# A six-round loop written out in the vector, scalar and tensor engines' programs of a graph layer

**Profiler page.** The page is one execution under the profiler, slowest core; times in us unless marked ns, Lnnn a source line. Parts: engine busy times, 40 slices in busy tenths (PEclk is TensorE's granted clock), DMA queues, the critical chain, the costliest instruction groups (busy, mean ns, idle before and its releaser), DMA issues.

```text
span 1855.5 us, 34787 instructions
## 1 busy us (share of the span) xinstructions
PE 1721.0 (93%) x8524; PEld 1428.4 (77%) x8524; DVE 1670.5 (90%) x4729; ACT 1297.6 (70%) x2195; POOL 1077.5 (58%) x1209
## 2 busy tenths in 40 slices
PE   4799999999999999999999999999999999999964
PEld 3688888877878787887878788787878778788743
DVE  4789999989989898998989899998989899899965
ACT  2587777767767677776777777776767678677732
POOL 0467667766767676666666666666667642222242
PEclk9899999999999999999999999999999999999987
DMA  4388778887878787777878788787877877677541
GB/s 140 94 265 254 255 250 241 243 236 232 251 219 236 236 242 229 237 233 238 243 222 251 223 247 248 216 252 207 254 226 233 237 246 244 211 249 246 204 143 60
DMA packets 151049, 417.30 MB, mean 225 GB/s; under 512 B 48227, under 2 KB 48852, under 8 KB 150894
## 3 DMA queue, kind: packets, MB, share of 16 engines
q1 hardware_dynamic: 102126, 312.24, 54.0%
q0 software_dynamic: 48768, 103.63, 20.9%
HBM read 186.59 MB, written 233.42 MB: 226 GB/s over the span
## 4 chain that ended last, share of the span: by engine, by line
PE 76%; DVE 12%; issue 8%; ACT 2%; DMA 1%; DVEq 1%; SPq 0%; POOLq 0%; ACTq 0%
PE pR L1109 9%; PE pT L1165 9%; PE pR L1110 9%; PE pR L1113 9%; PE pL L1109 7%; PE pL L1110 7%; PE pL L1113 7%; PE pA L1193 5%; PE pA L1109 4%; PE pA L1110 4%; PE pA L1113 4%; DVE z_T_lo L660 2%; DVE y_rows L645 2%; DVE xst_bn L656 1%; DVE z_src L761 1%
## 5 line engine op out<-in xcount | busy, mean ns | idle before, releaser
L459 POOL DMA_INDIRECT dense_edges<-rec_stage x504 | 606.2, 1203 | 206.8 <-issue 115.6
L960 ACT ACTIVATE z_rows<-x_rows,xst_rs_nm 128x511 f32<-128x511 f32 x392 | 296.8, 805 | 132.2 <-DVE xst_rs_nm L627 132.2
L1109 PE MATMUL pR<-ws_hi,z_T_hi 128*128 128x512 f32 x784 | 323.1, 412 | 0.0
L1109 PE MATMUL pL<-ws_hi,z_T_hi 128*128 128x512 f32 x784 | 318.2, 406 | 0.0
L1110 PE MATMUL pR<-ws_lo,z_T_hi 128*128 128x512 f32 x784 | 310.3, 396 | 0.0
L656 DVE BATCH_NORM_STATS2 xst_bn<-x_rows 128x6 f32<-128x512 f32 x392 | 264.3, 674 | 51.0 <-issue 51.0
L1110 PE MATMUL pL<-ws_lo,z_T_hi 128*128 128x512 f32 x784 | 309.8, 395 | 0.0
L960 ACT ACTIVATE out_rows<-y_rows,yst_rs_nm 128x512 f32<-128x512 f32 x392 | 296.3, 805 | 0.0
L651 DVE BATCH_NORM_STATS2 yst_bn<-y_rows 128x6 f32<-128x512 f32 x392 | 270.1, 689 | 6.8
L976 ACT ACTIVATE z_T_hi<-pT 128x1024 fp32r<-128x1024 f32 x196 | 201.2, 1026 | 101.4 <-PE pT L1165 93.8
L471 POOL DMA_INDIRECT dst_rows<-in_x,edge_idx x102 | 102.7, 1007 | 265.4 <-DVE ya_rows L781 251.8
(11 more groups left out here) (137 smaller groups left out, 3274.2 us busy)
## 6 DMA issues: line engine op xcount, KB each, us to landing
pass_b_sums<-sums SPq DMA_DIRECT2D x196, 514.0 KB
x_rows<-in_x SPq DMA_DIRECT2D x196, 512.0 KB, 4.9
result<-out_rows SPq DMA_DIRECT2D x196, 512.0 KB
dense_edges<-rec_stage POOLq DMA_INDIRECT x504
edge_idx<-dense_edges SPq DMA_DIRECT2D x102, 1.5 KB
src_rows<-in_x,edge_idx POOLq DMA_INDIRECT x102, 5.7
dst_rows<-in_x,edge_idx POOLq DMA_INDIRECT x102, 3.9
dst_sums<-pass_b_sums,edge_idx POOLq DMA_INDIRECT x102, 4.2
```

What stands on the lines that cost most here:

```text
L459: pool.indirect_dma_start(out=dense[:, :], out_offset=bass.IndirectOffsetOnAxis(ap=STG[:, u, j, 3:4], axis=0), in_=STG[:, u, j, 0:3], in_o ...
L960: return a.activation(to, rows, ACT.Identity, bias=st[4][:, slot, t:t + 1], scale=st[3][:, slot, t:t + 1])
L1109: m_.matmul(bank, chunk(hi, k), w_hi[:, k, :], start=start and k == 0, stop=False)
```

**Old kernel.**

| what | value |
|---|---|
| median of 3 runs | 1858.78 us (1857.04 to 1859.94) |
| profiled execution | 1857.18 us, its span 1855.5 us |
| TensorE matmul busy | 1721.0 us, 93% of the span |
| VectorE busy | 1670.5 us, 90% |
| ScalarE busy | 1297.6 us, 70% |
| GpSimd busy | 1077.5 us, 58% |
| mean granted TensorE clock | 0.968 |
| instructions in the span | 34787 |
| transfers of instructions | 1.11 MB and 0.33 MB, in 135 and 20 packets |

**Computes.**

```python
h = layer_norm(x, gamma, beta)
summed = segment_sum(h[src], dst, num_segments=n)
mean = summed / maximum(cnt, 1.0)[:, None]
out = relu(mean @ W_l.T + b_l + h @ W_r.T)
result = _layernorm(x + (out + x))
```

**Patch.** The three engines' programs have no loop any more: every round is built with its number known, so that slots, addresses and semaphore values are constants. The operations of a round and their order stay.

```diff
-FIRST, LOOP_FROM, LOOP_TO = -3, 16, 94
+FIRST = -3
...
     def times(self, m, k):
 
-        if self.reg is None:
-            return m * self.at + k
-        return self.reg * (m * self.per) + (m * self.at + k)
+        return m * self.at + k
...
     def turn(self, n, m=1, k=0):
 
-        if self.reg is None:
-            return m * (self.at // n) + k
-        return self.reg * (m * (self.per // n)) + (m * (self.at // n) + k)
-
-
-def run_rounds(eng, last, body):
-
-
-    loops = max(LOOP_TO - LOOP_FROM, 0) // BODY
-    for at in range(FIRST, LOOP_FROM):
-        body(at, None)
-    with eng.Fori(0, loops) as reg:
-        for u in range(BODY):
-            body(LOOP_FROM + u, reg)
-    for at in range(LOOP_FROM + BODY * loops, last):
-        body(at, None)
+        return m * (self.at // n) + k
...
             def fast():
-                run_rounds(dve, LAST, one_round)
+                for q in range(FIRST, LAST):
+                    one_round(q)
...
             def fast():
-                run_rounds(act, LAST, one_round)
+                for q in range(FIRST, LAST):
+                    one_round(q)
...
             def fast():
-                run_rounds(pe, LAST, one_round)
+                for q in range(FIRST, LAST):
+                    one_round(q)
```

More of the change, by code:

```diff
@@ L40, with __init__ @@
 MARGIN = 320
-FIRST, LOOP_FROM, LOOP_TO = -3, 16, 94
+FIRST = -3
 class Step:
-    def __init__(self, at, total, per, reg=None):
-        self.at, self.total, self.per, self.reg = at, total, per, reg
+    def __init__(self, at, total):
+        self.at, self.total = at, total
     def plus(self, k):
-        return Step(self.at + k, self.total, self.per, self.reg)
+        return Step(self.at + k, self.total)
     def exists(self):
-        return self.reg is not None or 0 <= self.at < self.total
+        return 0 <= self.at < self.total
     def times(self, m, k):
-        if self.reg is None:
-            return m * self.at + k
-        return self.reg * (m * self.per) + (m * self.at + k)
+        return m * self.at + k
     def slot(self, n):
-        assert self.per % n == 0
         return self.at % n
     def turn(self, n, m=1, k=0):
-        if self.reg is None:
-            return m * (self.at // n) + k
-        return self.reg * (m * (self.per // n)) + (m * (self.at // n) + k)
-def run_rounds(eng, last, body):
-    loops = max(LOOP_TO - LOOP_FROM, 0) // BODY
-    for at in range(FIRST, LOOP_FROM):
-        body(at, None)
-    with eng.Fori(0, loops) as reg:
-        for u in range(BODY):
-            body(LOOP_FROM + u, reg)
-    for at in range(LOOP_FROM + BODY * loops, last):
-        body(at, None)
+        return m * (self.at // n) + k
 def gnn_kernel(nc, x, src, dst, w_l, b_l, w_r, gamma, beta, out):
@@ L256, in node_rows, with steps_of, window_of @@
         def node_rows(dram, s):
[L258 to L262, removed]
+            base = min(s.at * GROUP, N - GROUP)
+            rows = dram[base:base + GROUP, :]
             return rows.rearrange("(p t) d -> p t d", t=PAIR)
         def window_rows(w):
[L267 to L275, removed]
+            return dense[w.at * STRIDE:w.at * STRIDE + WINDOW, :]
+        def steps_of(q):
+            return [Step(2 * q + h, NG) for h in range(2)]
+        def window_of(q, lag):
+            return Step(q - lag, NW)
         def rows_stored(eng, stores, w):
-            need = Step(ready_step(w.at) if w.reg is None else 2 * w.at + 8, NG, 2 * BODY, w.reg)
+            need = Step(ready_step(w.at), NG)
             for d in range(len(stores)):
@@ L378, in one_round @@
             def one_round(q):
-                for h, s in enumerate(steps_of(q, None)):
-                    if h == 0 and window_of(q, None, 4).exists():
-                        a_load(window_of(q, None, 4))
+                for h, s in enumerate(steps_of(q)):
+                    if h == 0 and window_of(q, 4).exists():
+                        a_load(window_of(q, 4))
                     if s.plus(-1).exists():
@@ L496, in one_round @@
             def one_round(q):
-                first, second = steps_of(q, None)
+                first, second = steps_of(q)
                 if first.exists():
                     copied_stats(first)
-                if window_of(q, None, 5).exists():
-                    gather_window(window_of(q, None, 5))
+                if window_of(q, 5).exists():
+                    gather_window(window_of(q, 5))
                 if second.exists():
@@ L504, in one_round @@
                 scatter(q)
-                if window_of(q, None, 8).exists():
-                    scatter_out(window_of(q, None, 8))
+                if window_of(q, 8).exists():
+                    scatter_out(window_of(q, 8))
             def fast():
@@ L790, in window_y_aggr, with one_round @@
                 v.bn_aggr(ya[1][:, w.slot(2), :], ya[0][:, w.slot(2), :]).then_inc(a_yvar, 1)
-            def one_round(q, reg):
-                w5, w6, w7, w8 = (window_of(q, reg, lag) for lag in (5, 6, 7, 8))
+            def one_round(q):
+                w5, w6, w7, w8 = (window_of(q, lag) for lag in (5, 6, 7, 8))
                 def sources_scaled():
@@ L837, in window_ends @@
                         window_y_aggr(w7)
-                first, second = steps_of(q, reg)
+                first, second = steps_of(q)
                 step_b(first, None, sources_scaled, None, selected, None, counts_inverted)
@@ L1027, in window_out, with one_round @@
                              scale=ya[3][:, i:i + 1]).then_inc(a_out, 1)
-            def one_round(q, reg):
-                w5, w6, w8 = (window_of(q, reg, lag) for lag in (5, 6, 8))
+            def one_round(q):
+                w5, w6, w8 = (window_of(q, lag) for lag in (5, 6, 8))
                 def nothing():
@@ L1169, in step_b @@
                 n = s.plus(1)
-                if s.reg is None and s.at == -1:
+                if s.at == -1:
                     pe.wait_ge(s_wlo, 2 * KC)
@@ L1207, in dst_columns, with one_round @@
                 m_.transpose(PU[:, 0:LANES], DB[:, :], ident[:, :]).then_inc(a_D, 1)
-            def one_round(q, reg):
-                w5, w6 = window_of(q, reg, 5), window_of(q, reg, 6)
-                first, second = steps_of(q, reg)
+            def one_round(q):
+                w5, w6 = window_of(q, 5), window_of(q, 6)
+                first, second = steps_of(q)
                 step_b(first)
```

**Predicted.** VectorE was taken to set the woven stage's pace, its loop's back edge the largest pause; 80 rounds at 16.83 us take 1346.4 us instead of 1416.62 us, 70.2 us less, giving 1788.5 us, range 1779 to 1799 us.

**Effect.** The kernel now needs 3.4% less time.

| | before | after |
|---|---|---|
| median | 1857.91 us (4 runs, 1856.78 to 1859.94) | 1795.01 us (4 runs, 1792.26 to 1796.26) |
| span of the profiled execution | 1855.5 us | 1794.5 us |
| mean granted TensorE clock | 0.968 | 0.981 |
| TensorE idle in the 80 rounds around the old loop | 52.3 us | 2.5 us |

The changed kernel takes 0.9658 of the time before (95% interval 0.9642 to 0.9675), 62.9 us less.

The account below looks back on a forecast made before the run.

Parts of the forecast that it names:

- 80 rounds as a whole: From z_src at 295.78 us to z_src at 1712.40 us, around the loop: 1416.62 us before, with pauses, slower clock, register arithmetic.
- The period without the loop: Woven stage, loop removed: VectorE's 16.83 us a round should be the period, not TensorE's 16.71 us.
- TensorE's 16.71 us: Woven stage: TensorE alone needs 100.26 us for six rounds, 16.71 each; at that period the gain would be 79.8 us.
- 80 rounds times 16.83 us: Rounds around the old loop: 1346.4 us in place of 1416.62 us, 70.2 us less, all on the path.
- The few microseconds that the prediction allowed for: Rounds without the loop: small waits between two nearly equal engines would take some microseconds off the gain.
- the fear of slow supply: Three long programs supplied too slowly: 2 us pause in each of 78 rounds, about 1945 us; chance of slower 0.02.

**Why the prediction was right, and 6.5 us short.**

**The main cause.** VectorE's jump back at the end of six rounds (an edge of its loop) held it for about 4.2 us, twelve times, on the path of every round, and the change took these pauses out. With VectorE's rounds alone written out, and the other two engines still looping, the kernel took 1793.61 us, 0.9655 of before; the whole change gave 0.9658. With the other two written out and VectorE looping it took 1858.04 us, 0.9996 of before. Loops of TensorE and ScalarE cost nothing that can be measured here.

**It is the pause, by the edge and by the distance.** With twelve rounds in the body and five edges in place of twelve the time fell by 31.9 us, 4.6 us for each edge that went, and the five pauses kept their length (3.97 to 4.89 us). Twelve jumps over two instructions paused VectorE for 0.4 us each and left the time at 0.9684 of before. With VectorE alone written out, 103 blocks of instructions came on the queue that serves it and others, where it was 135; at 128 instructions to a block its fewer instructions account for 7.5 of the 32, and the other 24.5 are two for each jump back, which had them fetched again. In each of the twelve pauses such a block starts to arrive 2.05 to 2.58 us after the jump, and VectorE goes on 1.79 to 1.86 us after that start. Twelve holds of 4.7 us put into the straight program brought the loss back: 0.9984 of before.

**What a pause costs.** The prediction didn't price the parts but took 80 rounds as a whole, 1416.62 us, so all of them were in its sum. From VectorE's timeline of before they are: 56.2 us in the twelve rounds with a pause, over their neighbours' 16.91 us (51.0 us of it idle); 7.0 us in the rounds behind them, which take 16.97 to 18.47 us while TensorE, after 4 us of waiting, works at a granted clock of 0.57 to 0.79 in eight microseconds where it is 1.00 elsewhere; 5.5 us of register work, as 78 rounds at 16.91 us against 16.84 us written out; and 0.5 us at the loop's entry. That makes 69.2 us of the 69.4 us by which the 80 rounds were over 80 times 16.84 us.

**The period without the loop: right.** The forecast was VectorE's 16.83 us and not TensorE's 16.71 us, from two neighbouring rounds that were written out already. Most rounds after take 16.83 to 16.85 us, and TensorE now waits 2.5 us in 80 rounds where it waited 52.3 us. VectorE waits for no other engine in them, and each of its own small pauses makes the round longer, so it is VectorE that sets the pace. The 16.71 us came from TensorE's rows of 1612.24 to 1712.50 us, which lie for the larger part in the loop's last trip and not in rounds written out; there TensorE, behind after a pause, ran without a gap. Had TensorE's 16.71 us been taken, the forecast would have been 1779.0 us.

**The step that was mis-sized: 80 rounds times 16.83 us, 1346.4 us.** They took 1351.76 us. Fifteen of them are 0.2 to 0.4 us longer than 16.84 us, 4.6 us in all, and the other 0.8 us are 16.84 in place of 16.83. Each of the fifteen holds one small pause of VectorE: in ten it is 0.28 to 0.33 us with no data awaited, in five 0.22 to 0.24 us ahead of an operation that takes VectorE's own result. In the changed kernel those at one operation (gst_mv) stand 1152 = 9 x 128 instructions of VectorE's program apart, which is 16 rounds of 72 instructions each, and all fifteen are whole multiples of 128 apart; of nine such places in 16 rounds three show a pause. With four instructions more in the stream they moved to other operations and kept their period of 16 rounds. The prediction took VectorE to have never waited in the written-out rounds. The trace of before has four such pauses there, at 100.40, 139.86, 171.27 and 230.49 us, each 0.28 to 0.31 us; the pair of rounds from which 16.83 us was read, at 278.95 and 295.78 us, happens to have none. A mean over the written-out rounds would have held them, though it would have erred to the other side: the eight rounds from 160.22 to 295.78 us average 16.94 us, 1355.5 us for 80. The few microseconds that the prediction allowed for were to be waits between two nearly equal engines; what came was VectorE's own. The Trainium skill, Runtime: NRT & Kernel Launch, Instruction fetch mechanics, calls the crossing from one block of a straight program to the next mostly hidden, with blocks of 16 KiB or 256 instructions; here it shows at some operations with 0.3 us, at a spacing in multiples of 128 instructions, and the queue that serves VectorE, the one whose count moved when VectorE alone was written out, moves 8.2 KB at a time (120 transfers for 0.98 MB). For VectorE the measurement decides: 128. The queue whose count grew from 20 to 70 with TensorE's and ScalarE's longer programs does move 16.4 KB at a time (70 for 1.15 MB).

**The ends, taken as unchanged.** The profiled execution after reached the 80 rounds 2.1 us later and took 1.7 us more behind them. The run with VectorE alone written out reached the same place at 295.68 us, as before did (295.78 us). All six traces in which TensorE's and ScalarE's rounds are written out, two of them from another chip, reached it later, at 296.70 to 298.09 us, and in the set-up TensorE's matmuls reached their full pace later there (at 28.74 us in the changed kernel, at 26.07 us before). So the 2.1 us go with these two programs and not with VectorE's. With one trace of each kernel that is likely and not shown, and why it should be so stays open.

**How the 6.5 us add up.** The 80 rounds gave 5.4 us less than forecast and the ends took 3.8 us, 9.2 us in the two profiled executions; the one before was 1.6 us faster than the median that the forecast started from, and the one after 1.3 us slower than its median, which leaves 6.3 us. Rounding is the rest.

**The range and the fear of slow supply.** 1795.01 us lies in the range of 1779 to 1799 us. The rival to the forecast, pauses of 2 us in each round from the supply of three long programs, didn't come; what came was 4.6 us in 80 rounds.

**Open.** What lets a jump go without a fetch. VectorE's over two instructions had none and its jump over 506 had one each time; nothing between was tried on VectorE. The other engines' loops show no pause: in the trace of before ScalarE goes on 0.19 to 0.22 us after its jump over 240 instructions and TensorE at once after its own over 582 instructions and 512 matmuls, with no transfer between 400 and 1690 us on the queue that TensorE's longer program fills. So the length of the jump alone does not decide it on every engine alike. Open too is why only three of nine places 128 instructions apart show a pause.

**What to carry to other kernels.**

Look for a loop's edge in the timeline of each engine by itself: an idle time that recurs once a trip with nothing awaited. Write out, or give longer trips, on the engine where that lies on the path, which may be one of three. The count of instruction transfers helps: here the loop that cost time had its blocks fetched again on every trip, and TensorE's, which cost none, fetched nothing. Price the written-out round by a mean over many rounds and not by two neighbours, since a straight program has small pauses of its own; and where two engines are within 1% of each other (16.84 and 16.71 us), the slower one sets what the removal gives.

**What was not expected of the hardware.**

- A jump back over 506 instructions holds VectorE for 3.56 to 4.48 us in two traces, a jump over two for about 0.4 us. With a body twice as long it is 3.97 to 4.89 us. ScalarE's jump over 240 instructions and TensorE's over a longer body than VectorE's show no such pause.
- VectorE's loop had more instructions fetched than its straight program: the queue that serves it and others brought 135 blocks with the loop and 103 without, and two blocks for each jump are not explained by the number of instructions executed.
- A straight VectorE program pauses for up to 0.33 us at places that lie multiples of 128 instructions apart, and four instructions more ahead of them move the pauses to other operations.
- A hold of 4.7 us on VectorE costs 5.1 us: behind it TensorE's granted clock is 0.57 to 0.81 over eight or nine microseconds, and VectorE's next round takes up to 18.4 us.
